# Edge stage: the products of x and of the context for both streams of a pair ahead of those with the product of the two

### What does this kernel compute?

```python
pl = _lin(x_loc, w_pl, b_pl)
pc = _lin(xc, w_pc, b_pc)
x_joint = jnp.concatenate([x_loc, xc, pl * pc], axis=-1)
q = _lin(x_joint, w_q, b_q)
k = _lin(x_joint, w_k, b_k) * _lin(cmd, w_pk, b_pk)[:, None, :]
v = _lin(x_joint, w_v, b_v) * _lin(cmd, w_pv, b_pv)[:, None, :]
...
s = (q @ w1)[:, :, None] + (k @ w2)[:, None, :]
edge_score = edge_score + jnp.where(adj == i, s, 0.0)
...
prob = jax.nn.softmax(logits, axis=-1)
message = jnp.einsum('bij,bjd->bid', prob, v)
x_ctx = _lin(jnp.concatenate([xc, message], axis=-1), w_mu, b_mu)
```

### Which lines change?

For both streams of a pair, the products of x and of the context come first, and then, in a second loop, those of mT. The order of the sums in a bank changes with it: one opening product per stream (b = 0, c = 0) instead of one per entry. A wait for `pl_ok` is added, since the first products now overwrite the bank that pl was read from. The number of products is the same.

```diff
                     for s in pair:
                         pe.wait_ge(columns_ok, round_(i, t, s))
+                        pe.wait_ge(pl_ok, turn(i, s))
+                        for c, part in enumerate((xg[s], xcT[s])):
+                            for b in range(EB):
+                                pe.matmul(PS[:, X[s], b * VAC:(b + 1) * VAC], part[:, b * S:(b + 1) * S], w_vac[s][:, b, c, :],
+                                          start=(c == 0 and b == 0), stop=False)
+                    for s in pair:
                         pe.wait_ge(m_ok, round_(i, t, s))
-                        joint = [xg[s], xcT[s], mT[s]]
                         for b in range(EB):
-                            for c in range(3):
-                                mm = pe.matmul(PS[:, X[s], b * VAC:(b + 1) * VAC], joint[c][:, b * S:(b + 1) * S], w_vac[s][:, b, c, :],
-                                               start=(c == 0), stop=(c == 2))
+                            mm = pe.matmul(PS[:, X[s], b * VAC:(b + 1) * VAC], mT[s][:, b * S:(b + 1) * S], w_vac[s][:, b, 2, :],
+                                           start=False, stop=(b == EB - 1))
                         mm.then_inc(v_raw, 1)
```

### Where does the old version spend its time?

How to read it: one execution, slowest core, us unless ns; L and a number is a source line. 1 busy time by engine, 2 the same in 40 slices (tenths; PEclk the granted TensorE clock), 3 DMA queues, 4 the chain that set the end, 5 groups by cost and what they waited for, 6 DMA issues and landing times. The chain is left out here.

```text
span 1706.9 us, 32998 instructions
## 1 busy us (share of the span) xinstructions
PE 1345.7 (79%) x10056; PEld 968.6 (57%) x10056; DVE 1196.3 (70%) x3112; ACT 757.4 (44%) x2595; POOL 639.6 (37%) x873
## 2 busy tenths in 40 slices
PE   4786877877857889999985566659999996884995
PEld 3665656666635556666664444335555555763774
DVE  3787777868846678888873677658888884443554
ACT  1443443443417577778773233423333322331441
POOL 0442433424321112122211355645454522665663
PEclk9998999999979899999998677779999997897998
DMA  5000000000059992000000133441211103112334
GB/s 183 1 0 0 0 0 0 0 0 0 0 130 202 201 198 49 0 0 0 0 0 15 52 108 108 144 132 50 73 50 57 66 26 102 40 40 68 83 87 157
DMA packets 135914, 103.34 MB, mean 61 GB/s; under 512 B 26630, under 2 KB 126986, under 8 KB 133538
## 3 DMA queue, kind: packets, MB, share of 16 engines
q1 hardware_dynamic: 131298, 93.98, 22.6%
q0 software_dynamic: 4544, 8.47, 1.5%
HBM read 43.63 MB, written 59.70 MB: 61 GB/s over the span
## 5 line engine op out<-in xcount | busy, mean ns | idle before, releaser
L428 POOL TENSOR_TENSOR scored<-lifted,is_type 128x512 f32<-128x512 f32 x64 | 81.4, 1271 | 300.9 <-ACT lifted L362 300.9
L939 ACT ACTIVATE weight<-PS,head_nmax 128x128 f32<-128x128 f32 x512 | 144.8, 384 | 17.4 <-DVE head_nmax L1072 17.3
L1819 PE MATMUL PS<-x3T,diag 128*128 128x256 f32 x512 | 142.2, 401 | 0.6 <-DVE x3T L1940 0.5
L1877 ACT ACTIVATE diag<-ident,decay 128x128 f32<-128x128 f32 x256 | 86.3, 393 | 95.3 <-PE PS L1819 77.1
L369 ACT ACTIVATE prob<-logit,neg_max 128x128 f32<-128x128 f32 x128 | 50.0, 393 | 174.7 <-DVE neg_max L482 174.7
L1933 DVE SCALAR_TENSOR_TENSOR grown<-x3T,decay_now,PS 128x256 f32<-128x256 f32 x256 | 111.7, 477 | 17.8 <-PE PS L1808 3.4
L303 PE MATMUL PS<-ident,ac 128*128 128x128 f32 x512 | 72.6, 293 | 58.3 <-ACT v_tok L354 58.3
L1940 DVE TENSOR_SCALAR x3T<-PS 128x512 f32<-128x512 f32 x128 | 88.4, 691 | 17.7 <-PE PS L1819 11.7
L1072 DVE TENSOR_REDUCE head_nmax<-PS 128x4 f32<-128x512 f32 x128 | 85.3, 679 | 21.3 <-PE PS L800 21.3
L1819 PEld LDWEIGHTS PS<-x3T,diag 128*128 128x128 f32 x512 | 89.7, 195 | 17.7 <-ACT diag L1877 1.4
L303 PEld LDWEIGHTS PS<-ident,ac 128*128 128x128 f32 x512 | 60.5, 148 | 68.5 <-DVE ac L458 63.2
(11 more groups left out here) (343 smaller groups left out, 3727.8 us busy)
## 6 DMA issues: line engine op xcount, KB each, us to landing
rows_d<-no_row SPq DMA_DIRECT2D x7, 3640.0 KB, 43.1
x_part<-xn_d SPq DMA_DIRECT2D x16, 1024.0 KB, 4.6
xn_d<-xn_high SPq DMA_DIRECT2D x32, 256.0 KB, 2.7
xn_d<-xn_low SPq DMA_DIRECT2D x32, 256.0 KB, 2.9
xnT<-rows_d SPq DMA_DIRECT2D x78, 65.0 KB, 1.9
gateT<-y_d SPq DMA_DIRECT2D x16, 256.0 KB, 5.7
rows_d<-no_row SPq DMA_DIRECT2D x1, 3705.0 KB, 43.2
xT<-in_xT SPq DMA_DIRECT2D x1, 2048.0 KB, 8.8
```

Source lines behind the costliest of these rows:

```text
L428: pool.tensor_tensor(scored[s][:, :, 0:2, :], lifted[s][:, :, :, :], is_type[s][:, :, 0:2, :], ALU.mult)\
L939: ins = act.activation(weight[s][:, n, :], PS[:, 4 + 2 * s + r % 2, j * S:(j + 1) * S], ACT.Exp, bias=head_nmax[s][:, n:n + 1])
L1819: mm = pe.matmul(PS[:, bank(j, g), (g % 2) * DI:(g % 2 + 1) * DI], diag[:, j % DIAGS, g, :], state[(j - 1) % RING][:, g, :], start=False, ...
L1877: ins = act.activation(diag[:, j % DIAGS, g, :], ident[:, :], ACT.Copy, scale=decay[:, g, bass.ds(c * STEPS + j, 1)])
```

### How long did it take before?

| what | value |
|---|---|
| median of 3 runs | 1708.26 us |
| profiled execution, its own time | 1708.65 us |
| its span in the profile | 1706.9 us |
| granted TensorE clock, mean | 0.908 of full speed |
| PE busy | 1345.7 us (79%) |
| DVE busy | 1196.3 us (70%) |
| ACT busy | 757.4 us (44%) |
| POOL busy | 639.6 us (37%) |

### What happened to the run time?

Run time stayed within half a per cent, up by 0.3%.

| | before | with the change |
|---|---|---|
| median of 20 runs each | 1704.57 us | 1710.86 us |
| lowest to highest | 1702.6 to 1710.77 us | 1706.11 to 1715.17 us |
| ratio, with its 95% interval | 1 | 1.003 (1.0019 to 1.004) |
| profiled execution: own time, span | 1708.65, 1706.9 us | 1707.75, 1706.0 us |
| mean granted TensorE clock, profiled execution | 0.908 | 0.903 |

What follows compares the result with a forecast made beforehand. The prediction took VectorE's fixed order to set the pace in the edge stage's steady half round. Only about 1 us of VectorE's waits was counted as won: 1708.3 - 1 = 1707 us, range 1702.5 to 1711.5 us.

Steps and rivals of the forecast that it cites:

- TensorE's gap between pc and the products: Edge stage, steady half round: products needing no mT fill about 0.4 us, so all products end some 0.4 us earlier.
- Neither stream's sum moves VectorE's read of the score columns: Edge stage: all products 0.4 us earlier, first stream's sum 0.5 us later, near 225.9; both well ahead of VectorE's read at 227.71.
- The first stream's later sum might bind: Starts of turns in the edge stage: first stream's sum, about 0.5 us later, binds; part of the slower case at 1720 us.
- What TensorE gains is added to its wait ahead of the transposes: Edge stage: TensorE's gain of about 0.4 us only lengthens its 1.41 us wait ahead of the transposes.
- the strongest way to a slower time: Edge stage: later first sum binds at turn starts and longer wait lowers TensorE's clock; 1720 us, slower by over 0.5%: 0.04.
- The clock half of it: Ahead of the transposes: a wait of 1.8 instead of 1.41 us lowers TensorE's granted clock for part of the rounds.
- the half about the sum: Starts of turns in the edge stage: the first stream's sum, ready about 0.5 us later, binds there.
- About 1 us is won where VectorE waits for these products: Edge stage, mostly second stream at turn starts: about 1 us counted, since the first stream's transposes still stand ahead.
- Its 4.5 us for all 64 reads: Edge stage: VectorE's wait for these products before reading columns, 2.4 us in 34 reads, so about 4.5 us in 64.

### Why was the prediction right in most of its steps and wrong in its sum?

The main cause of the slower time: TensorE's idle stretch ahead of the transposes grew from 1.41 to 1.80 us, and in four of the 20 steady half rounds of the edge stage (a half round is the time from one pair's start to the other pair's) the granted clock then fell from 1.00 to 0.50 for some 3 us, just where VectorE waits for TensorE. Each such half round took 12.96 or 12.97 instead of 11.61 us, 5.4 us for the four; at one turn's start the clock stayed low some 3.5 us longer, for another 0.9 us. The edge stage ended 4.9 us later, and the kernel's median went from 1704.57 to 1710.86 us. With the same change and one useless product in that idle stretch (1.37 us left of it) no steady half round was long, and the stage ended at 487.06 us, as it had before the change (487.04). With the new order kept and only the early start taken back, the wait was 1.41 us again, and no steady half round was long.

- *TensorE's gap between pc and the products is filled, and all products end 0.4 us earlier.* Right: 4.00 us after pc's start instead of 4.39.
- *Neither stream's sum moves VectorE's read of the score columns.* Right: that read came 4.33 us after mT's start both before and after. The prediction put the first stream's later sum near 225.9 us. By the trace before, that sum ended at 225.64 us (225.24 + 0.40), so 0.5 us later is 226.1, still well ahead of the read at 227.71.
- *The first stream's later sum might bind.* It does not: with the streams put back in their old order, so that this sum came early, but with the early start kept, the kernel was as slow (1.0033, 1.0014 to 1.0052); with the new order and the late start it was level with the kernel before (0.9998, 0.9978 to 1.0018).
- *What TensorE gains is added to its wait ahead of the transposes*, with no price in the sum. This is the step that failed. The size was right (1.80 us), but the price was put at nothing, and it measured about 5 us. The wait had been read as slack because nobody waited for TensorE in it. With the longer wait, part of the work behind it (transposes of prob, messages) ran at the lower clock, and VectorE waits for that work. The prediction had named a lower clock behind the longer wait as part of the strongest way to a slower time, together with the first stream's later sum, at 1720 us. The clock half of it came, at about 5 us instead of 12; the half about the sum did not.
- *About 1 us is won where VectorE waits for these products.* Its wait did fall, from 2.4 to 0.9 us in 34 reads, but nothing was won: with the clock kept up by the useless product, the stage ended 0.02 us later than before. VectorE waits that much longer at its next step, for the transposes (rows below). The prediction had seen that these transposes stand in the way, and should have counted none of the wait. Its 4.5 us for all 64 reads was too much as well: the wait comes at turn starts, of which the 34 reads already hold three of four, and the trace before has 3.1 us for the 64.
- The forecast of 1707 us was 4 us too low. That the measured 1710.86 us lies inside the stated range, near its upper end, is luck: forecast and range were reckoned from 1708.26 us, the median of three runs, and the median of 20 is 1704.57 us. As a difference, the forecast was about 1 us faster, at most 3.2 us slower, and about 5 us slower was measured.

VectorE's two waits at the start of the second turn (timeline; first the kernel before, then the change with the useless product):

```profile
156.08 0.17 DVE L458 TENSOR_TENSOR ac<-PS,edge_b 128x16 f32<-128x16 f32 x1 [0.79 <-PE PS L294]
157.04 2.16 DVE L468 SCALAR_TENSOR_TENSOR scored<-PS,ac,is_type 128x128 f32<-128x128 f32 x8 [0.79 <-PE PS L303]
...
155.61 0.17 DVE L464 TENSOR_TENSOR ac<-PS,edge_b 128x16 f32<-128x16 f32 x1 [0.29 <-PE PS L298]
157.08 2.16 DVE L474 SCALAR_TENSOR_TENSOR scored<-PS,ac,is_type 128x128 f32<-128x128 f32 x8 [1.30 <-PE PS L309]
```

What stays open: why the clock falls in only four or five of the 20 steady half rounds although all of them have the same 1.80 us, and which half rounds these are. The traces show where it fell, not what decided it. No run tried waits between 1.41 and 1.80 us or longer ones in the steady part, and the half rounds were read in one execution of each kernel.

### What carries over to other kernels?

Idle time of TensorE is not free to move about. Here the upper clock held with two short waits in every steady half round (one that cost 0.39 us ahead of the products, and 1.41 us ahead of the transposes); with both joined into one of 1.80 us, and the same products, it did not always hold. Before work is pulled ahead of a wait that binds elsewhere, look at what TensorE does right after the lengthened idle stretch: if other engines wait for that work, compare the granted clock there before and after. Both cures worked here: the late start put back (1.41 us), and a useless product in the stretch (1.37 us). And where a difference is a few microseconds in a kernel of 1700, compare the end of the changed stage and the intervals between its repeated instructions; the spans of two single executions (1706.9 and 1706.0 us) hid it here.

### What was not expected of the hardware?

A stretch of 1.80 us without products, in a loop where the clock otherwise stood at 1.00, was followed by 0.50 in four of 20 steady half rounds with the change and in five with the streams in their old order; stretches of 1.41 and 1.37 us were in none of 20 each. With more TensorE work in the loop (0.43 us per half round) the stage ended 4.87 us earlier than with the change alone, 0.64 us of which lies ahead of the first half round.
